# Loops over batches written out in a six-stage transformer kernel: the same instructions with constants for registers

## The edit

Both methods `turns` run their rounds with a loop of the program that writes the kernel, so that every round stands in the engine's text once, with its number known: all four in `ExpertChoice`, all eight in `Attention`. The arithmetic, the buffers, the order of the work within a round, and what each round waits for stay.

```diff
     def turns(self, eng, prepare, experts):
 
         prepare(0)
-        with eng.Fori(0, B // 2 - 1) as i:
-            experts(i, True)
-        experts(B // 2 - 1, False)
+        for i in range(B // 2):
+            experts(i, i + 1 < B // 2)
...
         first()
-        with eng.Fori(0, B // 2 - 1) as i:
-            step(i * 2, 0, True, True)
-            step(i * 2 + 1, 1, True, True)
-        step(B - 2, 0, True, False)
-        step(B - 1, 1, False, False)
+        for n in range(B):
+            step(n, n % 2, n + 1 < B, n + 2 < B)
```

## What the kernel has to compute

```python
x = x + 0.5 * _L0_ffn_ref(_layernorm(x))      # stage 0: each of 8 experts takes its 64 best tokens of every sequence
x = x + _L0_attn_ref(_layernorm(x))           # stage 1: attention inside patches of 20 tokens, 16 heads of 8
x = x + 0.5 * _L0_ffn_ref(_layernorm(x))      # stage 2: as stage 0
x = x + 0.5 * _L1_ffn_ref(_layernorm(x))      # stage 3: each token takes its two best of 8 experts, and a shared one
x = x + _L1_attn_ref(_layernorm(x))           # stage 4: causal attention with relative positions, 16 heads of 8
x = x + 0.5 * _L1_ffn_ref(_layernorm(x))      # stage 5: as stage 3
```

## Baseline

| | us |
|---|---|
| median of three runs | 1163.5 (1159.11 to 1166.86) |
| the profiled execution | 1162.2 |
| its span in the trace | 1160.1 |
| stage 0, experts choose | 0 to 154 |
| stage 1, first attention | 154 to 321 |
| stage 2, experts choose | 321 to 478 |
| stage 3, tokens choose | 478 to 697 |
| stage 4, second attention | 697 to 946 |
| stage 5, tokens choose | 946 to 1160 |

### Its profile

The page is one execution under the profiler, slowest core; times in us unless marked ns, Lnnn a source line. Parts: engine busy times, 40 slices in busy tenths (PEclk is TensorE's granted clock), DMA queues, the critical chain, the costliest instruction groups (busy, mean ns, idle before and its releaser), DMA issues.

```text
span 1160.1 us, 22892 instructions
## 1 busy us (share of the span) xinstructions
PE 883.5 (76%) x7803; PEld 685.4 (59%) x7803; DVE 705.1 (61%) x2219; ACT 465.0 (40%) x808; POOL 213.8 (18%) x248
## 2 busy tenths in 40 slices
PE   3599946676664999459899944687888767989992
PEld 3388823444452888449788832344445446878881
DVE  6577666777746666783344436788888545334442
ACT  1133314666631333434355521355555532444550
POOL 7200010000010000157233321000000023713331
PEclk9999965999975999759999986789999866989997
DMA  8960000000000000001400020000000000130003
GB/s 241 291 105 0 1 1 1 2 0 0 1 1 1 1 0 1 1 6 53 111 22 22 21 81 1 1 2 1 0 0 0 1 1 22 54 99 20 23 22 112
DMA packets 43402, 38.28 MB, mean 33 GB/s; under 512 B 6047, under 2 KB 36134, under 8 KB 43328
## 3 DMA queue, kind: packets, MB, share of 16 engines
q1 hardware_dynamic: 38784, 28.84, 9.7%
q0 software_dynamic: 4544, 8.47, 2.2%
HBM read 22.59 MB, written 15.61 MB: 33 GB/s over the span
## 4 chain that ended last, share of the span: by engine, by line
PE 50%; DVE 26%; issue 8%; ACT 6%; POOL 5%; DMA 3%; DVEq 0%; SPq 0%; ACTq 0%; POOLq 0%
PE bank L1039 7%; PE banks0to L534 6%; POOL l_ffn_sorted L903 5%; PE banks0to L542 5%; PE bank L553 4%; PE banks0to L1002 4%; PE banks0to L1003 3%; PE bank L1025 3%; PE banks0to L1004 3%; DVE score_max L1240 3%; PE bank L1477 2%; PE banks0to L1457 2%; PE banks0to L1462 2%; DVE ln_stats L174 2%; PE bank L1486 1%
## 5 line engine op out<-in xcount | busy, mean ns | idle before, releaser
L776 DVE TENSOR_TENSOR hidden<-silu_gate,banks0to 128x512 f32<-128x512 f32 x110 | 75.5, 688 | 174.9 <-PE banks0to L1004 174.9
L1409 ACT ACTIVATE normed_T<-banks0to 128x1024 f32<-128x1024 f32 x80 | 82.1, 1026 | 110.0 <-PE banks0to L1462 109.9
L940 ACT COPY hidden<-bank 128x512 f32<-128x512 f32 x110 | 64.7, 588 | 142.3 <-PE bank L1025 142.3
L1039 PE MATMUL bank<-l_w,hidden 128*128 (+1 forms) x880 | 117.8, 277 | 3.0 <-ACT hidden L940 3.0
L1039 PEld LDWEIGHTS bank<-l_w,hidden 128*128 128x128 f32 x880 | 110.5, 194 | 13.3 <-issue 3.8
L1240 DVE TENSOR_REDUCE score_max<-banks0to 128x8 f32<-128x1024 f32 x80 | 97.8, 1223 | 24.8 <-PE banks0to L1462 21.2
L909 POOL DMA_INDIRECT l_ffn_results<-normed_T,stacks_and_choice x78 | 76.7, 983 | 176.2 <-DVE normed_T L798 170.2
L189 POOL TENSOR_TENSOR ln_rstd<-ln_var_eps,minus_half 128x4 f32<-128x4 f32 x24 | 24.6, 1026 | 412.0 <-DVE ln_var_eps L182 412.0
L421 DVE SCALAR_TENSOR_TENSOR expert_sum<-bank,gate,expert_sum 128x128 f32<-128x128 f32 x224 | 62.9, 344 | 36.0 <-PE bank L553 36.0
L534 PE MATMUL banks0to<-stacks_and_choice,l_w 128*128 128x128 f32 x512 | 77.8, 297 | 0.0
L934 ACT ACTIVATE silu_gate<-banks0to 128x512 f32<-128x512 f32 x110 | 65.8, 598 | 27.9 <-PE banks0to L1004 25.0
(11 more groups left out here) (240 smaller groups left out, 1809.6 us busy)
## 6 DMA issues: line engine op xcount, KB each, us to landing
l_ffn_sorted<-empty_row SPq DMA_DIRECT2D x2, 2535.0 KB, 22.8
stacks_and_choice<-l_ffn_sorted SPq DMA_DIRECT2D x26, 195.0 KB, 4.5
l_w<-in_L_ffn_w_e SPq DMA_DIRECT2D x2, 2048.0 KB, 12.9
stacks_and_choice<-l_ffn_results SPq DMA_DIRECT2D x8, 512.0 KB, 5.6
l_w<-in_L_ffn_w SPq DMA_DIRECT2D x1, 2048.0 KB, 10.6
l_ffn_results<-normed_T,stacks_and_choice POOLq DMA_INDIRECT x78, 2.3
x_tokens<-in_L_attn_x SPq DMA_DIRECT2D x4, 256.0 KB, 3.9
l_ffn_sorted<-stacks_and_choice,row_places POOLq DMA_INDIRECT x64, 2.3
```

The source lines that it names most:

```text
L776: v.tensor_tensor(net.hidden[:, i % 2, :], net.sil[:, i % 2, :], net.bank[2 + i % 2], ALU.mult).then_inc(self.gated.sem, 1)
L1039: ins = mm(net.bank[5 + i % 2][:, 0:D], net.hiddenT[:, i % 2, f, :], w2, start=(f == 0), stop=(f == FT - 1))
L1409: nc.scalar.activation(net.pT[:, i % 2, :, :], net.scores[:, 1], ACT.Exp).then_inc(self.exps.sem, 1)
```

## Expected

TensorE was taken to set the pace in the expert-choice stages, VectorE in the attentions. Gains of 4.0 + (3.8 + 2.2) + (0.7 + 3.1) = 13.8 us gave a forecast of 1149.7 us, range 1144 to 1157.

## Measured

New time over old: 0.9844, so faster.

The changed kernel takes 1145.3 us (median of 4 runs, 1142.9 to 1146.4) against 1163.3 us of the kernel before, run beside it: a ratio of 0.9844, 95% interval 0.9807 to 0.988. It is faster by 18.0 us, where 13.8 were forecast; the time lies within the forecast range. The profiled execution took 1145.8 us, with a span of 1143.9 us, 16.2 us less than the span before.

The account below looks back on a forecast made before the run.

Parts of the forecast that it names:

- Table loads (4.0): Expert-choice stages: without the load at the back edge, 1.01 us saved at each of two edges in two stages.
- the two stretches: Expert-choice rounds, first to third L528: 4.50 us after a back edge, 3.49 us in the last round.
- The first rounds, counted at nothing: Expert-choice first rounds keep their load; no gain counted, at most 1.28 us per stage, none where TensorE is still busy.
- Edges in the first attention (3.8): First attention: removing the back edge saves 1.88 us, twice, 3.8 us.
- I take the two windows as the price: First attention: an edge is priced as the round with it minus the round without, 19.87 - 17.99 = 1.88 us.
- the rival on the stall at the edges: First attention: edge stall is the clock's, only 0.54 us per edge goes, register gains half hidden; 1154.4 us, chance 0.14.
- Register operations (2.2 and 3.1): Attentions: register operations behind blocking waits go, 0.36 us per round in the first, 0.52 in the second, six rounds each.
- the second attention's edges (0.7): Second attention: VectorE covers the load, only its branch shows, 0.37 us idle before L1163, twice.
- Fewer falls: Second attention: none of three rounds at lower clock remains, 1.1 us each; 1146.4 us, chance 0.16.
- The longer text (nothing): Four written-out stages: an estimated 20 more TensorE instruction packets cost nothing; rival of exposed fetches 1173.7 us, chance 0.04.
- half of the register gains of 5.3 us: In the edge-stall rival: 2.0 us subtracted for half-hidden register gains, leaving 9.1 us of the 13.8.
- the upper end of the range: Whole kernel: 1157 us, from the register costs' lower bounds, 2.7 us less gain, and more clock falls.

Follow-up runs that it names:

- fillers: Identity transposes nobody reads, put in TensorE's waits; in all longer waits: changed kernel 1132.3 us (0.9755), kernel before 1151.8 us (0.9899).
- Fillers that came with pauses: Changed kernel with identity transposes while TensorE waits ahead of each expert-choice stage's first round (32 beside VectorE's search, six behind): ratio 0.9846.

## Afterwards

### Why the prediction was right, and where not

*The total.* Direction and range were right, the size was 4 us short. Against the terms:

*Table loads (4.0).* The price of the load, read from the two stretches, was right: 1.01 us forecast, and 1.01 us measured when the load alone was moved ahead of the wait. A round gained 1.15 us, 4.6 us for four, since the register work of the other loops, VectorE's above all (0.11 us), cost something here too and was counted at nothing. The reason behind the price was half of it: not that a load is made each round, but that it stands behind the wait for TensorE. That the compiler puts a load at each loop head, 16 in all with loops and 8 without, agrees with the Trainium skill (ScalarE activation tables: per-element evaluation and per-set limits, Table sets in the compiler and the runtime), which says that loads are placed per block. The first rounds, counted at nothing, gained 0.6 and 1.2 us in this pair of profiles. That isn't shown to be the change's: in the kept profiles without fillers there they take 26.9 to 27.8 and 26.6 to 27.8 us with all of the stage's loops written out, and 27.6 to 28.0 and 26.8 to 28.1 us with loops on some engines or all. With only ScalarE's or only VectorE's loop written out, so with the load ahead of the wait or behind it, they differ by 0.06 and 0.16 us (27.87 and 27.93; 26.83 and 26.99): at the lower clock level the first L533 takes 2.07 us (1.16 at full clock) and covers the load, as forecast. What differs is the clock: the second stage's first round has 0.88 before and 0.91 after. Under full clock the cover is gone, and the entry would have cost 1.17 us.

*Edges in the first attention (3.8).* The step that failed is "I take the two windows as the price". The 1.88 us held a fall of the clock. It went with the edge, and other falls came in rounds without one, 1.5 us each, and in the last round, 2.5 us. The edge itself is 0.5 to 0.8 us at full clock. This is the mechanism of the rival on the stall at the edges, but with a better outcome elsewhere than it forecast. That the stage gained nothing at all belongs to this pair of profiles: from the first to the last add the three kernels with all the attention's loops and no fillers take 119.5, 119.6 and 123.1 us, the five profiles of the written-out text without fillers 116.9 to 119.7, in the mean 2.8 us less, about half of the 6.0 forecast.

*Register operations (2.2 and 3.1), and the second attention's edges (0.7).* These were right at full clock. In the first attention 0.36 us per round was forecast and 17.99 - 17.68 = 0.31 measured; VectorE's part 0.21 for 0.22, TensorE's 0.13 for 0.14. In the second 0.52 was forecast and 25.82 - 25.25 = 0.57 measured; an edge 0.37 was forecast and 26.21 - 25.82 = 0.39 measured. The first round had 0.24 us of its own. Five whole rounds at full clock go from 26.06 + 2 x 26.21 + 2 x 25.82 = 130.1 to 126.3 us: 3.9 us, where 3.8 was forecast for the stage.

*The clock in the second attention (counted at nothing).* The other 4.4 of its 8.3 us are the clock's. "Fewer falls" was a rival with 0.16, and it came: three falls of 26.90 - 25.82 = 1.08, 1.29 and 1.02 us before, one of 1.16 us after, 2.2 us; and the two last rounds, at 0.96 and 0.86 in place of 0.90 and 0.68, take 2.2 us less (put down to the clock by these levels alone). This is no accident of one pair. In the five kernels without fillers whose VectorE loops in this attention, three to five of the five whole rounds have a granted clock under 0.97; in the seven profiles in which it is written out, with VectorE's loop alone written out among them (none), it is none to two. So fewer falls came with VectorE's loop written out; why was not tested.

*The longer text (nothing).* Right: 67 packets for "some 65", and no loss with TensorE alone written out.

*What was to be seen.* Eight loads and 3.5 us at the round changes: yes. 1.92 us before the add: in the rounds at full clock, and 2.3 to 3.4 us in the whole rounds where it fell. Six equal rounds of 17.6 us in the first attention: no; they are equal only at full clock. Rounds of 25.4 to 25.7 us in the second: 25.25, a little less. Two of the working's small sums are off, without effect on the forecast: half of the register gains of 5.3 us is 2.7 and not 2.0, and the upper end of the range adds up to 1157.9.

So what comes off the path at full clock is 4.6 us in the expert-choice stages, some 3 in the first attention (five rounds at 0.31, two edges at 0.5 to 0.8) and 3.9 in the second: about 11.5 us, where the two profiles differ by 16.2 and the medians by 18.0. That the sum of 13.8 came near is chance in part: an edge term too large in the first attention and a clock term of nothing in the second stood against each other. How large the clock's part is on average is known only roughly; it differs from one execution to the next, and the loops let it fall even with fillers. Why some edges do so (both before, one of two with fillers, none with only the expert-choice loops written out) was not isolated.

### What to carry to other kernels

A table load costs by its place: look whether the idle time before it ends on another engine, and if so put it ahead of the wait; in a loop exchanging two waits did it. Before a window is taken as the price of something, compare windows of equal granted clock only, and say apart what the clock did. Where TensorE stands a microsecond at a time in every round, matmuls whose result nobody reads, put into those waits, can be worth nearly as much as the tuning itself: here 1145.1 to 1132.3 us by the medians of the two kernels, 12.8 us, beside the change's 18.0.

### What the hardware showed that was not expected

- A constant wait and a register-valued wait are not the same instruction stream: of two waits ahead of an activation, the register form lets the table load stand behind the first; moving the load ahead of it brought 1.01 us per round, with the same load of 1.28 us.
- An activation starts 0.01 to 0.02 us behind a table load when it waits for nothing else (103.19 + 1.28 to 104.48, and 102.97 + 1.28 to 104.27); no drain is seen.
- A fall of TensorE's clock to the lower level costs 1.1 to 1.5 us in a round of 17.68 us (granted clock 0.91 to 0.93) and mostly 1.0 to 1.2 us in one of 25.25 us (0.93 or 0.94), though VectorE sets the pace in both: its idle time behind TensorE before the add is 3.42 in place of 1.92 us in the first, 2.32 in place of 1.92 us in the second.
- Fillers that came with pauses didn't hold the clock (whether by the pauses or by their number was not separated): full from 33.0 to 36.4 us and at the lower level from there to 53.5 us.
